# Adaptive-norm RWKV and FP4 SwiGLU layer: set-up and steps in one block, with the set-up's loads, shares and down pieces placed anew

**Profiler page.** One profiled execution on the slowest core, in us unless ns is written; L12 is line 12 of the kernel. 1 busy time (PEld: TensorE's weight loads), 2 busy tenths in 40 slices (PEclk: granted clock), 3 DMA queues, 4 the chain that ended last, 5 costly groups with the idle time before them and its releaser, 6 DMA issues.

```text
span 2316.2 us, 51017 instructions
## 1 busy us (share of the span) xinstructions
PE 2155.0 (93%) x14272; PEld 1404.5 (61%) x14272; DVE 2088.3 (90%) x3228; ACT 1334.2 (58%) x2786; POOL 1274.8 (55%) x1805
## 2 busy tenths in 40 slices
PE   5354799999999999999999999999999999999987
PEld 1243566666666666666666666666666666666643
DVE  6669899999999999999999999999999999999865
ACT  4466665666656665566656666566655666566211
POOL 5345555655566555665556555665556655565331
PEclk9567899999999999999999999999999999999998
DMA  6320122222222222222222222222222222222221
GB/s 190 119 74 10 45 62 54 69 57 64 63 49 72 59 64 63 64 56 61 63 55 68 57 64 63 67 59 55 62 63 64 57 60 63 71 56 48 53 48 44
DMA packets 302451, 146.84 MB, mean 63 GB/s; under 512 B 266929, under 2 KB 266929, under 8 KB 301113
## 3 DMA queue, kind: packets, MB, share of 16 engines
q1 hardware_dynamic: 297984, 143.28, 25.3%
q10 hardware_dynamic: 4160, 0.02, 0.1%
HBM read 63.47 MB, written 16.86 MB: 35 GB/s over the span
## 4 chain that ended last, share of the span: by engine, by line
PE 81%; DVE 5%; issue 4%; POOL 2%; ACT 1%; DMA 1%; DVEq 0%; SPq 0%; POOLq 0%; ACTq 0%
PE bank L1186 56%; PE bank L1283 18%; PE bank L1202 6%; PE bank L269 1%; POOL mixed L842 1%; DVE tq L358 1%; DVE amax L350 1%; DMA h2T<-h2l 1%; DVE h2l L365 0%; DVE nq L360 0%; DVE h L1134 0%; DVE h L356 0%; DVE bank L354 0%; ACT sq L370 0%; POOL rw L865 0%
## 5 line engine op out<-in xcount | busy, mean ns | idle before, releaser
L1186 PE MATMUL bank<-w_gu,xT 128*128 128x352 f16 x6144 | 929.1, 313 | 14.1 <-DMA xT<-hxl 10.6
L1186 PEld LDWEIGHTS bank<-w_gu,xT 128*128 128x128 f16 x6144 | 601.1, 98 | 341.1 <-DMA xT<-hxl 11.0
L1186 PE MATMUL bank<-mixed,w_pr 128*128 128x256 f16 x4608 | 516.4, 273 | 6.8 <-POOL mixed L842 6.8
L1186 PEld LDWEIGHTS bank<-mixed,w_pr 128*128 128x128 f16 x4608 | 452.2, 98 | 73.9 <-ACT mixed L927 7.1
L1283 PE MATMUL bank<-w_dn,h2T 128*128 128x512 f16 x2112 | 475.6, 384 | 20.7 <-DMA h2T<-h2l 15.5
L1283 PEld LDWEIGHTS bank<-w_dn,h2T 128*128 128x128 f16 x2112 | 207.8, 99 | 264.9 <-DMA h2T<-h2l 19.3
L934 ACT ACTIVATE sg<-bank 128x352 f32<-128x352 f32 x256 | 118.5, 463 | 323.9 <-PE bank L1186 323.3
L292 ACT ACTIVATE before<-bank,a_before 128x128 f32<-128x128 f32 x768 | 274.7, 480 | 16.2 <-ACT before L285 12.8
L420 POOL TENSOR_SCALAR st<-st 128x1 f32<-128x1 f32 x128 | 122.2, 955 | 283.6 <-DVE st L416 280.0
L292 ACT ACTIVATE mixed<-bank,a_now 128x128 f32<-128x128 f32 x768 | 278.1, 549 | 0.0
L370 ACT ACTIVATE sq<-h 128x704 bf16<-128x704 f32 x128 | 100.7, 787 | 274.5 <-DVE h L356 274.3
(11 more groups left out here) (118 smaller groups left out, 3091.9 us busy)
## 6 DMA issues: line engine op xcount, KB each, us to landing
xa<-in_L_attn_x_dram SPq DMA_DIRECT2D x64, 256.0 KB, 2.7
x<-in_L_attn_x_dram SPq DMA_DIRECT2D x64, 256.0 KB, 2.8
out_dram<-x SPq DMA_DIRECT2D x64, 256.0 KB, 2.0
tab<-mod_dram SPq DMA_DIRECT2D x8, 1024.0 KB, 4.6
h2T<-h2l SPq DMA_TRANSPOSE x256, 2.7
x<-in_L_wmod_dram SPq DMA_DIRECT2D x3, 1024.0 KB, 5.2
mixed<-in_L_wmod_dram SPq DMA_DIRECT2D x3, 1024.0 KB, 5.9
tab<-in_L_ffn_w_gate_dram SPq DMA_DIRECT2D x11, 256.0 KB, 4.7
```

Source lines behind the costliest of these rows:

```text
L1186: last = nc.tensor.matmul(out, left[k][a], right[k][b], start=(k == 0 and i == 0), stop=(k == n - 1 and i == 2))
```

**Starting point.**

| what | value |
| --- | --- |
| median of 3 runs | 2320.36 us (2319.1 to 2321.88) |
| the profiled execution | 2318.02 us, span 2316.2 us |
| TensorE matmul, whole span | 2155.0 us busy, 93% |
| VectorE, whole span | 2088.3 us busy, 90% |
| ScalarE, GpSimd | 58%, 55% |
| 0 to 58 us | TensorE 32.74 us, VectorE 40.40 us busy of 58.00, granted clock 0.94 |
| 58 to 116 us | TensorE 19.95 us, VectorE 40.71 us, clock 0.55 |
| 116 to 174 us | TensorE 29.68 us, VectorE 39.50 us, clock 0.66 |
| 174 to 232 us | TensorE 28.50 us, VectorE 52.33 us, clock 0.73 |
| 232 to 290 us | TensorE 46.68 us, VectorE 50.52 us, clock 0.86 |
| 1000 to 1058 us | TensorE 58.00 us, VectorE 55.16 us, clock 1.00 |

**Task.**

```python
B, T, H, I, BLOCK = 8, 1024, 512, 1408, 16

def fp4_quant_dequant(x):              # along the last dim, blocks of 16
    xb = x.reshape(x.shape[:-1] + (x.shape[-1] // BLOCK, BLOCK))
    scale = jnp.maximum(jnp.max(jnp.abs(xb), -1, keepdims=True) / 6.0, 1e-12)
    xn = xb / scale
    return (_GRID[jnp.searchsorted(_MID, jnp.abs(xn))] * jnp.sign(xn) * scale).reshape(x.shape)

def attn(x):
    shifted = pad(x)[:, :-1]           # one time step back
    k_in, v_in, r_in = (x * m + shifted * (1 - m) for m in (mix_key, mix_value, mix_receptance))
    k, v, r = k_in @ Wk.T, v_in @ Wv.T, sigmoid(r_in @ Wr.T)
    td = exp(-exp(time_decay))
    def step(carry, kv):               # scan over the 1024 time steps
        num, den = carry
        e, ek = exp(time_first + k_t), exp(k_t)
        out_t = (num + e * v_t) / (den + e)
        return (td * num + ek * v_t, td * den + ek), out_t
    return (r * wkv) @ Wo.T + bo

def ffn(x):                            # fp4_linear quantises x and w
    h = silu(fp4_linear(x, w_gate)) * fp4_linear(x, w_up)
    return fp4_linear(h, w_down)

sa, ca, ga, sb, cb, gb = split(silu(c) @ wmod, 6)      # c: 8x512, wmod: 512x3072
ga, gb = (sign(g) * max(abs(g), 0.25) for g in (ga, gb))
x = x + ga * attn(layernorm(x) * (1 + ca) + sa)        # x: 8x1024x512
x = x + gb * ffn(layernorm(x) * (1 + cb) + sb)
```

**Change tried.** Each engine's set-up and steps now stand in one block, so that an engine goes from its set-up to its steps when its own waits allow. SyncE waits once per row, on the row's rounding, before the loads of two rows on; modulation weights have four places (two of them in the memory of `w_dn`), and small vectors are loaded from ScalarE's queue. The projections' sixteen parts are done two per row in rows 2 to 9. ScalarE, not VectorE, copies the modulation rows out. The tables of shares are made in row 3, and the first tile's shares in rows 5 to 7. The clamps of the two gates, with their product with the bias (`modulation_ends`), move from row 6 of the set-up into step -5, behind the first row of `w_down`. A row of `w_down` is squared and rounded in three pieces, with the squares in PSUM, and in the filling steps the statistics of the next tile now stand between that row's scaling (k = 4) and its rounding (k = 5).

```diff
+        down = w_dn[:, :, :, :].rearrange("p a k n -> p (a k n)").bitcast(F32)
+        wmod_tile = [v[:, n * KC * H:(n + 1) * KC * H].rearrange("p (k n) -> p k n", k=KC) for v in (down, stage) for n in range(2)]
         modrow = [num[0:B, :, :].rearrange("b u n -> b (u n)")[:, 0:H], den[0:B, :, :].rearrange("b u n -> b (u n)")[:, 0:H]]
         mod_last = rw[0:B, :, :, :, :].rearrange("b c a k n -> b (c a k n)").bitcast(F32).rearrange("b (m n) -> b m n", m=4)
         modrow += [mod_last[:, m, :] for m in range(4)]
-        clamp = [ek[0:B, :, :].rearrange("b u n -> b (u n)"), ekv[0:B, :, :].rearrange("b u n -> b (u n)")]
-        cT = now[:, 0, :, 0:B]
+        clamp = [fin[0:B, :], flat(sg)[0:B, 0:H]]
+        cT = xT[:, 0, :, :].rearrange("p k n -> p (k n)").bitcast(F32).rearrange("p (k n) -> p k n", k=KC)[:, :, 0:B]
...
+        DOWN, PIECES = slice(0, 2 * NBH), [slice(n * H, min(n * H + H, I)) for n in range(3)]
+        down_sq = [bank[1 + n][:, 0:v.stop - v.start] for n, v in enumerate(PIECES)]
+        down_inv = ps_t[:, DOWN]
+        MOD_BANK = 7
+        MOD_ROW = {1: 0, 2: 1, 4: 2, 8: 3, 9: 4, 10: 5}
+        SMALL = 3
+        PR_FIRST = 2
+        AT_MOD = 1
+        def parts_of(j):
+            n = 2 * (j - PR_FIRST)
+            return (n, n + 1) if 0 <= n < 4 * KC else ()
...
+        def set_up_sync(sp):
+            def rows(j):
+                for m, w in enumerate((w_gate, w_up)):
+                    sp.dma_start(gu_src[j % 2][:, m, :], row_tile(w, j)).then_inc(wg_in[2 * (j % 2) + m], 16)
+            def modulation_weights(m):
+                sp.dma_start(wmod_tile[m % 4], wmod.rearrange("(k p) n -> p k n", p=P)[:, :, m * H:(m + 1) * H]
+                             ).then_inc(wmod_in[m % 2], 16)
+            rows(0)
+            modulation_weights(0)
+            rows(1)
+            modulation_weights(1)
+            for j in range(IC - 2):
+                sp.wait_ge(wg_v, wg_done(j, 4))
+                rows(j + 2)
+                for n in parts_of(j + 2):
+                    if n >= 4:
+                        sp.wait_ge(pr_t, n - 3)
+                    sp.dma_start(x2[:, n % 4, :], row_tile((wk, wv, wr, wo)[n % 4], n // 4)).then_inc(pr_in[n % 4], 16)
+                if j == 1:
+                    for n in range(2):
+                        ln1_load(sp, (0, n))
+                if j in (2, 4):
+                    modulation_weights(2 + (j - 2) // 2)
+                if j in (5, 6):
+                    sp.wait_ge(mod_t, j - 4)
+                    modulation_weights(j - 1)
+                if j == 7:
+                    down_load(sp, 0)
+            sp.wait_ge(pr_t, 4 * KC)
+            down_load(sp, 1)
...
+            def modulation(m):
+                act.wait_ge(mod_t, m + 1 if m < 2 else m + 1 + AT_MOD)
+                row, src = modrow[(0, 1, 2, 4, 3, 5)[m]], bank[MOD_BANK][0:B, :]
+                if m in (3, 4):
+                    row, src = to_pairs(row), plain(src)
+                if m in (1, 4):
+                    nc.scalar.activation(row, src, ACT.Identity, bias=1.0).then_inc(mod_s, 1)
+                else:
+                    nc.scalar.copy(row, src).then_inc(mod_s, 1)
+            for j in range(IC):
+                act.wait_ge(wg_v, wg_done(j, 4))
+                for m in range(2):
+                    square(gu_sq[m], gu_row[:, m * H:(m + 1) * H]).then_inc(wg_s, 1)
+                if j == 0:
+                    act.wait_ge(c_in, 16 * KC)
+                    nc.scalar.activation(cT, cT, ACT.Silu).then_inc(silu_s, 1)
+                if j == 1:
+                    for n, m in enumerate((share_k, share_v, share_r)):
+                        act.dma_start(mixw[:, n, :], chan(m.rearrange("a b h -> (a b h)")), allow_slow_non_contiguous=True
+                                      ).then_inc(mix_in, 16)
+                if j == 2:
+                    act.dma_start(decay[:, :], chan(time_decay), allow_slow_non_contiguous=True).then_inc(small_in, 16)
+                if j == 3:
+                    act.dma_start(bonus[:, :], chan(time_first), allow_slow_non_contiguous=True).then_inc(small_in, 16)
+                if j == 4:
+                    act.dma_start(hx[:, :], bo.rearrange("(a h) -> a h", a=1).to_broadcast([P, H])).then_inc(small_in, 16)
+                if j > 0:
+                    columns(j - 1)
+                for n in parts_of(j):
+                    r, m = n // 4, n % 4
+                    act.wait_ge(pr_t, n + 1)
+                    nc.scalar.activation(w_pr[:, m, 0, :, r * P:(r + 1) * P],
+                                         bank[n % 2][:, :].rearrange("p (k n) -> p k n", k=KC), ACT.Copy, scale=SW
+                                         ).then_inc(pr_s, 1)
+                if j in MOD_ROW:
+                    modulation(MOD_ROW[j])
+                if j == 4:
+                    ln1_normal(act, (0, 0))
+                if j == 5:
+                    act.wait_ge(mod_v, AT_MOD + 4)
+                    ln1_last(act, (0, 0))
+                if 5 <= j < 8:
+                    ln1_before(act, (0, 0), j - 5)
+                    ln1_now(act, (0, 0), j - 5)
+                if j == 9:
+                    act.wait_ge(small_in, 16 * SMALL)
+                    nc.scalar.activation(decay[:, :], decay[:, :], ACT.Exp).then_inc(silu_s, 1)
+                    nc.scalar.activation(bonus[:, :], bonus[:, :], ACT.Exp).then_inc(silu_s, 1)
+                    act.wait_ge(silu_s, 2)
+                    nc.scalar.activation(decay[:, :], decay[:, :], ACT.Exp, scale=-1.0).then_inc(silu_s, 1)
+            columns(IC - 1)
...
+        def modulation_ends(dve):
+            dve.wait_ge(small_in, 16 * SMALL)
+            dve.wait_ge(mod_s, MODS)
+            for m in (2, 5):
+                g = modrow[m]
+                link(dve, nc.vector.scalar_tensor_tensor(clamp[0], g, -1.0, g, ALU.mult, ALU.max))
+                link(dve, nc.vector.tensor_scalar(clamp[0], clamp[0], 0.25, None, ALU.max))
+                link(dve, nc.vector.tensor_scalar(clamp[1], g, 0.0, 2.0, ALU.is_ge, ALU.mult))
+                link(dve, nc.vector.scalar_tensor_tensor(g, clamp[1], -1.0, clamp[0], ALU.add, ALU.mult))
+            link(dve, nc.vector.tensor_tensor(hx[0:B, :], hx[0:B, :], modrow[2], ALU.mult))
...
+            for j in range(IC):
+                if j == 0:
+                    quantise_row(0, 1)
+                for k in (2, 3, 4):
+                    quantise_row(j, k)
+                if j < IC - 1:
+                    quantise_row(j + 1, 1)
+                for k in (5, 6):
+                    quantise_row(j, k)
+                if j == 3:
+                    ln1_stats(dve, (0, 0))
+                for n in parts_of(j):
+                    r, m = n // 4, n % 4
+                    dve.wait_ge(pr_s, n + 1)
+                    nc.vector.scalar_tensor_tensor(
+                        w_pr[:, m, 1, :, r * P:(r + 1) * P], bank[n % 2][:, :].rearrange("p (k n) -> p k n", k=KC), SW,
+                        w_pr[:, m, 0, :, r * P:(r + 1) * P], ALU.mult, ALU.subtract).then_inc(pr_v, 1)
+                if j == 3:
+                    share_tables(dve)
...
+            pe.wait_ge(const_p, 6)
+            for j in range(IC):
+                for n in parts_of(j):
+                    r, m = n // 4, n % 4
+                    if n >= 2:
+                        pe.wait_ge(pr_v, n - 1)
+                    pe.wait_ge(pr_in[m], r * 16 + 16)
+                    for k in range(KC):
+                        last = nc.tensor.transpose(bank[n % 2][:, k * P:(k + 1) * P], x2[:, m, k * P:(k + 1) * P], id32[:, :])
+                    last.then_inc(pr_t, 1)
+                if j > 0:
+                    transpose_gu(j - 1)
+                if j in MOD_ROW:
+                    modulation(MOD_ROW[j])
+                if j == 3:
+                    pe.wait_ge(mod_s, 2)
+                    for n, m in enumerate((1, 0)):
+                        for k in range(KC):
+                            at = (n * KC + k) * B
+                            last = nc.tensor.transpose(bank[MOD_BANK][:, at:at + B], modrow[m][:, k * P:(k + 1) * P], id32[0:B, 0:B])
+                    last.then_inc(mod_t, 1)
+                if j == 5:
+                    pe.wait_ge(mod_s, 3)
+                    ln1_transpose(pe, (0, 0))
+            transpose_gu(IC - 1)
...
         with nc.Block() as block:
-                    r = mixer_row(j)
-                    if r is not None:
-                        if r > 0:
-                            sp.wait_ge(pr_t, r * 4)
-                        for m, w in enumerate((wk, wv, wr, wo)):
-                            sp.dma_start(x2[:, m, :], row_tile(w, r)).then_inc(pr_in[m], 16)
-                    if r == 0:
-                        down_load(sp, 0)
-                    if r == 1:
-                        sp.wait_ge(mod_v, MOD_DONE)
-                        sp.dma_start(mod_dram[:, 0, :], hx[0:B, :]).then_inc(mod_out, 16)
```

(241 more changed lines are left out.)

132 lines of the change are left out of this document (14 added, 118 removed).

**Estimate beforehand.** The prediction took TensorE to bound the steady steps, unchanged, so time moves only ahead of the first gate product: 2320.4 - 35 (set-up) + 19 (fill) = 2304 us, range 2288 to 2318 us.

**After the run.** New time over old: 0.9864, so faster.

The changed kernel takes 2286.91 us (median, 2284.41 to 2289.38) against 2319.73 us for the kernel before in the same comparison: 0.9864 of the time, 95% interval 0.9851 to 0.9876, so 32.8 us or 1.4% faster. The range of 2288 to 2318 us missed it by about 1 us, on the fast side.

A forecast was written before the change was run, and what follows sets the result against it.

The forecast's parts named there:

- a shorter set-up: Set-up before the steps: VectorE leaves it near 95 us instead of 129.6 us, without the seam; gain about 35 us.
- the loss in the fill: Filling steps up to the first gate product: clamps 8 us plus late statistics 11 us, a loss of 19 us.
- the 8 us for the clamps: Step -5, ahead of the next mix: clamps moved out of the set-up add about 8 us of VectorE.
- the 11 us for the late statistics: Filling steps: norm factors and row's scales start 3 to 4 us later each, less 0.9 us; together about 11 us.
- 8 us for a row with two parts: Set-up rows: 6.2 us with nothing in the way, 8 us allowed with two projection parts, an estimate.
- an end near 95 us: Set-up: from row 2 at about 18 us, eleven rows end near 95 us.

**Why the prediction's direction held and its size did not.**

The prediction placed the change ahead of the first gate product, expected a gain of about 35 us from a shorter set-up and a loss of 19 us in the steps that fill the pipeline, and came to 2304 us. The kernel took 2286.9 us, 17 us less. By the traces the set-up, up to the first mix, became 39.2 us shorter and the fill, from there to the gate product, 6.6 us longer.

The step that failed is the loss in the fill. Of its two terms, the 8 us for the clamps were worth nothing, and the 11 us for the late statistics came to 8 to 10 us; what the rest of the change gives in the fill, the squares in PSUM among it, had no term. By the traces about 8 of the 17 us are the clamps, 4 the set-up, 3 the missing term and the rest the statistics.

**The set-up: right, and a little larger.** The main cause of the measured gain is the new place of the projection parts (a part is a quarter of one projection matrix, transposed and split): two per row in rows 2 to 9 instead of four per row in the last four. With the parts put back as four per row, and ScalarE's column copies behind them as before, the kernel took 2308.31 us, 21.4 us more, about two thirds of the gain of 32.8 us, and VectorE's first mix moved back by 20.1 us of the 39.2 us. What it brings back is a ring in which a row's transposes wait behind parts, the parts wait for their places, and the row loads wait with them; the transposes and the loads were not separated. With the set-up and the steps in two blocks again the kernel took 2292.28 us, 5.4 us more, and the first mix came 6.6 us later. That is 26.6 us of the 39.2 us. For the rest the traces show what left VectorE's set-up (the clamps, 8.2 us, and six copies of modulation rows, 4.0 us by adding their rows); no run isolates it, nor the earlier loads of the first rows. The prediction allowed 8 us for a row with two parts and an end near 95 us. Nine rows of 8 us from its 18 us end at 90 us, and it does not say what the other 5 us are; the nine rows took 8.3 us each, began at 16.14 us and ended at 91.20 us.

**The clamps: a term that was worth nothing.** The prediction charged 8 us for the clamps ahead of the second mix. They take 5.3 us there, and without them the kernel took 2288.14 us, no less. The second mix needs ScalarE's shares of the second tile as well (the two scaled copies that the mix adds), and those end just then: without the clamps VectorE idles 5.53 us in their place. The trace before had this wait too, 4.21 us of idle time ahead of the second mix:

```profile
148.87 1.76 DVE L1140 TENSOR_TENSOR mixed<-mixed,before 128x1536 f32<-128x1536 f32 x1 [4.21 <-ACT mixed L292]
```

The prediction added an engine's busy time to a chain without asking whether the engine has slack there.

**The late statistics: right, a little smaller.** The prediction charged 11 us, and with the statistics back at the head of the step the kernel took 2278.72 us, 8.2 us less (9.5 us by the traces). The norm factors do start 2.7 us later after the mix in step -3, and the wait lands on VectorE in front of its products with the row's scales, 2.81 us instead of 0.16 us. The largest part lies in step -4 (4.7 us), where VectorE also waits 1.72 us for TensorE's products. The changed kernel would be faster without this part of the change.

**The squares in PSUM: missing from the sum.** The diff moved the squares of the down rows from SBUF to PSUM, and the prediction gave it no price. With squares and inverse scales back in SBUF the kernel took 2299.32 us, 12.4 us more; with the inverse scales alone back it took 2287.38 us, the same. When VectorE rounds with both input tensors in SBUF, GpSimd's three norm factors take 2.6 us of work instead of 1.1 us (0.58 + 0.85 + 1.19 against 0.24 + 0.57 + 0.27), and VectorE waits for GpSimd at the end of the row. The trace before showed the sign of it: GpSimd's low halves took 4.76 us in each filling step and 3.38 us in the step behind them, where no down row is quantised. From its step -3, all engines:

```profile
180.26 4.76 POOL L842 TENSOR_TENSOR mixed<-mixed 128x512 f16<-128x512 f32 x3
...
181.61 2.40 DVE L399 SCALAR_TENSOR_TENSOR h<-sg,h 128x1408 f32<-128x1408 bf16 x1 [1.44 <-ACT sg L370]
...
187.74 0.89 DVE L1126 TENSOR_TENSOR h2l<-h2l,shi 128x1408 f16<-128x1408 f16 x1 [1.25 <-POOL slo L411]
```

With the statistics back at the head of the step, as in the kernel before, this step is 4.1 us shorter than before: the first rounding takes 1.75 us against 2.40 us, and VectorE waits 0.67 us against 1.44 us for squares and 0.16 us against 1.25 us for scales.

**What stays open.** The terms measured alone don't add up to the 6.6 us: 8.2 + 0 - 12.4 would shorten the fill by 4 us. The 12.4 us were measured with the late statistics, which put GpSimd's norm factors beside the rounding; in the kernel before they stood elsewhere. What does add up is the fill with the statistics put back: it takes 111.1 us, 2.9 us less than the 114.0 us before, and the late statistics add 9.5 us. How the 2.9 us divide was not measured. From mix to mix, the steps -5 to -2 took 18.4, 24.6, 26.4 and 27.8 us before and 22.3, 28.3, 24.2 and 28.3 us after; with the early statistics 21.5, 23.6, 22.3 and 25.6 us. Step -5 stays about 3 us longer than before in that kernel too; in the changed kernel VectorE waits 2.22 us there for the last modulation row. That the tail of the set-up now runs beside this step fits the run with two blocks, where it took 20.0 us, but its share was not measured alone. How much the three pieces gave by themselves, and what the squares' place is worth with the early statistics, was not tried.

**What to carry to other kernels.**

Before charging work that moves into a stage, look at what its engine waits for there: 5.3 us of VectorE in front of a wait for another engine cost nothing, while 0.9 us of statistics that another engine waits for, moved back behind the mix and the scaling, cost 8.2 us. Moving an operand to another memory can change the time of the engines beside it too: price it from rows of the neighbour with and without it. Where one row carries a loop of waits over four engines, spread side work thinly: two parts made a late row 7.4 us instead of 6.2 us, four made it 13 to 16 us.

**What the runs showed of the hardware.**

In the filling steps GpSimd slowed beside VectorE's rounding when both of its input tensors lay in SBUF, and not when the squares lay in PSUM. Beside the rounding with the squares in SBUF the first norm factor, an instruction on one element per partition, took 0.58 us, and 0.24 us beside the same rounding with the squares in PSUM. It also went the other way: in step -5 of the run with the squares in SBUF the three roundings took 4.06 us beside GpSimd's low halves, against 1.75 us in the changed kernel. The Trainium skill's page "SBUF — State Buffer", section "Who interferes with whom", states that a VectorE instruction with two SBUF inputs contends with a GpSimd instruction that reads SBUF, and that with at most one SBUF input, outside the two-port modes, it doesn't. For the rounding the traces agree, by the 0.58 and 0.24 us. In the run with early statistics the low halves, which began beside a scaling whose second input lies in PSUM, stayed at 3.39 us, which agrees as well.
